# Moving feed-forward steps out of the layer-norm stage into the attention loop

### What does this kernel compute?

```python
xn = layernorm(x)
q, k, v = split_heads(xn @ w_qkv)
q, k = rope(rmsnorm(q), rmsnorm(k))
s = softmax(q @ k.T / 8) @ v @ w_proj + b_proj
h = silu(xn @ (wg/127).T) * (xn @ (wu/127).T)
g = silu(h @ (wd/127).T)
out = x + s * g
```

### What was edited?

The layer-norm loop no longer runs the 13 feed-forward steps behind each of its last 14 blocks. Nothing else differs, so those steps are taken by `pump`, or by the loop that empties both generators after the attention.

```diff
             if tt >= 2:
                 for _ in range(26):
                     next(gen_prep)
-                if gen_holder:
-                    for _ in range(13):
-                        try:
-                            next(gen_holder[0])
-                        except StopIteration:
-                            pass
         bar_mid = P.barrier()
```

### What does the profiler show before the change?

The page is one execution under the profiler, slowest core; times in us unless marked ns, Lnnn a source line. Parts: engine busy times, 40 slices in busy tenths (PEclk is TensorE's granted clock), DMA queues, the critical chain, the costliest instruction groups (busy, mean ns, idle before and its releaser), DMA issues.

```text
span 10802.8 us, 105471 instructions; the slowest of 8 cores (10746.6 to 10802.8 us)
## 1 busy us (share of the span) xinstructions
PE 6558.8 (61%) x36514; PEld 2247.9 (21%) x37008; DVE 3393.4 (31%) x5281; ACT 4968.7 (46%) x5281; POOL 12.9 (0%) x28
## 2 busy tenths in 40 slices
PE   0023334336878777777777777755656667777742
PEld 0011111112222222222222222222222222222211
DVE  1233323322333333334234333333334321111122
ACT  0001101104656656666566566444444468878720
POOL 0000000000000000000000000000000000000000
PEclk9966666657777878888888888777777788889876
DMA  5421122221121211221221122111121100000023
GB/s 159 142 66 58 60 70 65 69 73 59 45 77 55 70 62 58 65 82 46 68 71 65 60 68 73 54 50 47 44 72 44 51 24 22 2 22 2 3 95 108
DMA packets 526054, 655.00 MB, mean 61 GB/s; under 512 B 76004, under 2 KB 370916, under 8 KB 520420
## 3 DMA queue, kind: packets, MB, share of 16 engines
q1 hardware_dynamic: 522084, 606.29, 18.1%
q0 software_dynamic: 3456, 41.94, 1.0%
HBM read 530.59 MB, written 117.44 MB: 60 GB/s over the span
## 4 chain that ended last, share of the span: by engine, by line
PE 39%; DVE 18%; ACT 17%; DMA 11%; issue 9%; SPq 5%; DVEq 0%; ACTq 0%; another core or an unknown queue 0%; POOL 0%; POOLq 0%
ACT big L853 12%; PE ps_b L238 12%; PE ps_a L238 8%; PE ps_s L238 8%; PE ps_pv L238 7%; SPq L233 5%; PE ps_z L238 4%; DVE zi L903 3%; DMA big<-ropes 3%; DMA big<-x_fm 2%; ACT big L581 1%; DVE big L575 1%; ACT big L578 1%; DMA big<-v_scr 1%; DMA big<-wuT 1%
## 5 line engine op out<-in xcount | busy, mean ns | idle before, releaser
L853 ACT ACTIVATE big<-ps_s,cbias 128x1024 bf16<-128x1024 f32 x4096 | 4242.1, 1151 | 2333.4 <-PE ps_s L238 2323.0
L238 PE MATMUL ps_s<-big 64*128 64x512 bf16 (+1 forms) x8694 | 1866.7, 418 | 911.7 <-ACT big L853 555.6
L238 PE MATMUL ps_pv<-big 128*64 128x512 bf16 x8192 | 1803.6, 437 | 58.1 <-ACT big L853 58.1
L238 PE MATMUL ps_b<-big 128*128 128x512 bf16 x4389 | 1315.8, 455 | 427.5 <-DVE big L588 188.4
L238 PE MATMUL ps_a<-big 128*128 128x128 bf16 (+1 forms) x5496 | 802.4, 313 | 769.0 <-DMA big<-ropes 714.6
L238 PEld LDWEIGHTS ps_s<-big 64*128 64x128 bf16 (+1 forms) x8704 | 507.4, 94 | 2152.9 <-issue 2099.1
L238 PE MATMUL ps_z<-big,onesb 128*1 128x512 bf16 x8192 | 850.8, 405 | 0.0
L238 PEld LDWEIGHTS ps_b<-big 128*128 128x128 bf16 x4608 | 477.2, 111 | 1178.6 <-issue 905.9
L238 PEld LDWEIGHTS ps_pv<-big 128*64 128x64 bf16 x8192 | 463.1, 109 | 1116.9 <-issue 1116.9
L238 PEld LDWEIGHTS ps_a<-big 128*128 128x128 bf16 x5632 | 472.5, 116 | 1037.2 <-issue 973.6
L387 DVE COPY big<-ps_a 128x512 f32<-128x512 f32 x192 | 132.5, 690 | 1308.8 <-PE ps_a L238 1304.1
(11 more groups left out here) (110 smaller groups left out, 3586.6 us busy)
## 6 DMA issues: line engine op xcount, KB each, us to landing
big<-xn_scr SPq DMA_DIRECT2D x1088, 128.0 KB, 2.4
big<-x_fm SPq DMA_DIRECT2D x192, 256.0 KB, 4.5
big<-wg_bf SPq DMA_DIRECT2D x192, 256.0 KB, 3.4
big<-wu_bf SPq DMA_DIRECT2D x192, 256.0 KB, 3.6
big<-wd_bf SPq DMA_DIRECT2D x192, 256.0 KB, 3.6
big<-ropec SPq DMA_DIRECT2D x128, 256.0 KB, 3.1
big<-ropes SPq DMA_DIRECT2D x128, 256.0 KB, 3.7
xn_scr<-big SPq DMA_DIRECT2D x128, 128.0 KB, 1.8
```

What stands on the lines that cost most here:

```text
L238: return e.matmul(o, l, r, start=st, stop=sp, tile_position=tp)
L853: ev_exp[c] = ac(lambda e, c=c, so=so, p=p: e.activation(out=pr6(c), in_=ps_s[:, so:so + 1024], func=AF.Exp, bias=cbias[:, p:p + 1], scale ...
```

### What were the times without the change?

| | |
|---|---|
| time, median of 2 runs | 10981.94 us (10907.46 to 11056.42) |
| the profiled execution's own time | 10804.32 us |
| its span, slowest core | 10802.8 us (cores 10746.6 to 10802.8) |
| TensorE busy | 6558.8 us, 61% |
| ScalarE busy | 4968.7 us, 46% (attention exp: 4242.1 us in 4096 of 1151 ns) |
| VectorE busy | 3393.4 us, 31% |
| x load, 192 of 256 KB | median 4.5 us from issue to landing |

### What was predicted before the run?

The first stage was taken as bound by one serial chain in TensorE's in-order queue. It loses some 670 us (546 plus about 128), the attention regains 80: about 590 us less, 10390 us, range 10180 to 10620.

### Faster or slower?

The changed kernel took 10328.49 us (median of 11 runs, 10157.98 to 10456.07), the kernel before 10872.04 us (median of 10, 10774.74 to 11099.89).

The account below looks back on a forecast made before the run.

Parts of the forecast that it names:

- First stage, ordinary block: Ordinary 512-token blocks of the first stage: without the feed-forward steps, 39 us saved in each of 14 blocks, 546 us.
- First stage, down projection: First-stage blocks with down-projection groups: 171 us against about 107; two such sets move out, about 128 us more saved.
- the steps were dear because they stood in line: First stage: TensorE's in-order queue holds each feed-forward step's serial chain, 50 us per ordinary block; stage loses some 670 us.
- The return to the attention: Attention loop: 182 moved steps need 728 more mixed chunks, replacing 364 QKV-only and 364 bare ones, costing 80 us.
- The rival, a fixed price of a QKV step: Attention: QKV-only chunks owe 2.67 us to their work; moved steps cost 590 us; with weaker first-stage gain, kernel ends at 10980.

### Why was the prediction right?

The prediction was 10390 us, from 10180 to 10620, 590 us less than before. The medians are 10328 us against 10872, and the spans of the two profiled executions differ by 638.7 us. That the time itself was hit to 62 us is in part luck: the forecast started from 10982 us, the median of two runs, 110 above the median of all ten. The main cause: 182 feed-forward steps left a stage in which they stood alone in line, and went to a place where the attention fills their waits: over the whole kernel, TensorE was idle for 427.5 us ahead of feed-forward matmuls before and for 10.4 us after. The stretch ahead of the first attention exp fell from 2518.9 to 1784.4 us; the attention grew by only 86.0 us.

In what follows a chunk is one of the attention's 4096 key chunks, with one exp. It is mixed while the pump hands out QKV steps and feed-forward steps in turn, QKV-only when the feed-forward is used up, and bare when both are.

- **First stage, ordinary block: right.** The forecast was 39 us saved in each of 14 blocks: 50 us of steps less about 11 for an x load that is no longer hidden. Four ordinary blocks from 1688.08 to 2115.70 us took 106.9 us each before, six from 1215.34 to 1627.61 us take 68.7 after: 38 us saved. From the V eviction to the next block's casts it is now 10.1 us, of which VectorE waits 9.35 for the x load; the forecast had 11 for the load and the steps around it.
- **First stage, down projection: right in kind, too small.** The prediction read one 171 us block against 107 and put two such sets at 128 us more. The blocks gave about 722 us in all, of which 14 x 38 = 532 are ordinary, so the sets were worth 190. The one block did not hold a whole set: the blocks that start at 1267.82, 1412.77, 2115.70 and 2257.51 us all hold down-projection groups, and they lost 61, 101, 74 and 105 us, together 188 more than four times 38.
- **That the steps were dear because they stood in line: shown, for a part.** With the same work in the same stage, but the feed-forward steps emitted between the QKV steps, the first exp came 278 us earlier on the same core (2234.2 against 2511.8), and the attention on it took 7770.9 us against 7790.8. So order alone accounts for 278 of the 722 us. The rest left with the steps. In the trace, TensorE worked 347 us on feed-forward matmuls there and stood 335 us ahead of them, waiting for weights or for the step's own chain. How much of the rest a better order could still have hidden was not tried.
- **The return to the attention: right.** The forecast was 80 us, measured 86.0, from the count of chunks of each kind: 728 more mixed ones, in place of 364 QKV-only and 364 bare ones. The mixed chunk kept its price, 2.07 us before and 2.05 after. A hit to 6 us is closer than the spread between the cores, so in part luck: with each core set beside itself the attention grew by 27 to 123 us.
- **The rival, a fixed price of a QKV step, fell, but not by the 86 us.** It held that the QKV-only chunks owe their 2.67 us to their work and not to the density of the steps, so that the 182 steps would cost 590 us. The 590 do not follow from that. Four mixed chunks hold one QKV and one feed-forward step and take (2.07 - 1.25) x 4 = 3.28 us more than bare ones. If every QKV step costs (2.67 - 1.25) x 2 = 2.84 of them, 0.44 us are left for the feed-forward step, and 182 of these cost 80 us. The forecast's sum is the same under both readings, so the measured 86 us do not tell them apart. A change of the density does. With the QKV steps spread at one in four chunks instead of one in two, such a chunk took 1.58 us instead of 2.60 (1200 us hold 760 of them, against 461 in the kernel before), and the kernel before became 497 us shorter in span (10305.9 against 10802.8). Above the bare 1.25 us, a QKV step costs (2.60 - 1.25) x 2 = 2.70 us when dense and (1.58 - 1.25) x 4 = 1.32 when sparse, which leaves about 1.96 of the 3.28 for a feed-forward step.
- **So the 86 us are a difference of two larger terms.** Estimated from these prices, the moved steps cost 182 x 1.96 = 357 us and thin out as many QKV steps, which saves 182 x 1.38 = 251: 106 us, near the 86. With the pump that gives QKV-only chunks one step in four in both kernels, where there is nothing left to thin out, the moved steps cost 311.6 us of attention. The change then gained 401.5 us of span (10305.9 to 9904.4) instead of 638.7.

TensorE took its matmuls in program order here, and a matmul whose operand was late held those behind it: after 6.11 us of waiting for a rope load, score matmuls without a wait of their own came directly behind the projection. The Trainium skill says on "TensorE: Matmul & The Clock Gate", section "The mechanism", that matmuls start and end in program order, and only weight loads are pulled ahead. This case's trace agrees with that order; what a late operand costs the matmuls behind it, here those 6.11 us, is read from the trace alone.

On "Perfetto Trace Analysis", section "Optimization Strategy", the Trainium skill says that interleaving regimes in which different engines are the most contended may improve performance. The runs agree: with the steps interleaved with the attention, TensorE's idle time ahead of feed-forward matmuls fell from 427.5 to 10.4 us. They add that a second filler next to the first can win back much of its own price, by the estimate above 251 of 357 us, since it thins out the other one's waits.

### What carries over to other kernels?

Price background work by the place in which it runs, not by its busy time: here a feed-forward step cost 722/182 = 4.0 us where it stood alone in line, and between attention chunks 311.6/182 = 1.7 us, or 86.0/182 = 0.5 us where it also thinned out other steps. Before moving filler work, count the slots of each kind that it takes, and measure the cycle in each kind from the same profile: here that sum gave 80 us, and 86.0 were measured. Such a sum does not tell why a slot is dear; thinning out the steps does. Here QKV steps in every second chunk made TensorE's queue stand for the attention too, and the same steps in every fourth chunk made the kernel before 497 us shorter, so spread such work over all the slots that are free, rather than fill some of them twice.

### What did the runs show of the hardware?

- The granted clock of TensorE was lower in the shortened first stage (0.56 from 500 to 1000 us, against 0.60 before), while TensorE was busy for 140 us of these 500, against 168 before. The stage became shorter all the same: matmuls are little of its layer-norm and QKV chain.
- The moved matmuls became cheaper by the move. In the first stage of the kernel before, at a clock of 0.60 to 0.67, a feed-forward matmul took 508 ns on average; in the mixed stretch of the changed kernel from 2000 to 7000 us, at a clock of about 0.85, it takes 431 ns.
- In the attention chunks that carry QKV steps alone the granted clock falls too, to 0.74, against 0.81 to 0.84 when the same steps are spread over twice as many chunks and 0.89 in bare chunks. How much of a dense step's 2.70 us is due to the clock, and how much to the waits themselves, was not measured apart.
